# First attention: three projection banks, first scores between the last transposes, query copies on ScalarE, weight pieces at another slot

**Profile.** The page is one execution under the profiler, slowest core; times in us unless marked ns, Lnnn a source line. Parts: engine busy times, 40 slices in busy tenths (PEclk is TensorE's granted clock), DMA queues, the critical chain, the costliest instruction groups (busy, mean ns, idle before and its releaser), DMA issues. The chain is left out here.

```text
span 1810.7 us, 39194 instructions
## 1 busy us (share of the span) xinstructions
PE 1554.4 (86%) x12604; PEld 1143.3 (63%) x12605; DVE 1110.4 (61%) x1945; ACT 824.6 (46%) x1516; POOL 706.7 (39%) x521
## 2 busy tenths in 40 slices
PE   4798798897977599999999994899978599999996
PEld 1433334234337478888888881777768478888885
DVE  4687787787868634444554441888868744444443
ACT  1563654645633355555554440566754322222221
POOL 2401303104000125555554431677760045556554
PEclk9899899898985799999999995799995799999998
DMA  4321311322228245555542222200006243333333
GB/s 134 111 71 47 123 62 46 116 69 97 67 89 279 90 148 139 139 139 139 136 116 46 45 34 52 70 25 24 25 1 233 86 134 61 58 58 59 60 59 44
DMA packets 104311, 159.85 MB, mean 88 GB/s; under 512 B 10810, under 2 KB 69998, under 8 KB 104110
## 3 DMA queue, kind: packets, MB, share of 16 engines
q1 hardware_dynamic: 73007, 117.52, 19.9%
q0 software_dynamic: 29952, 40.91, 12.9%
q10 hardware_dynamic: 1279, 0.46, 0.1%
HBM read 91.49 MB, written 67.37 MB: 88 GB/s over the span
## 5 line engine op out<-in xcount | busy, mean ns | idle before, releaser
L1243 PE MATMUL e_ph<-e_zTt,weights_a 128*128 128x256 f16 x3744 | 426.7, 275 | 29.9 <-issue 27.5
L1243 PEld LDWEIGHTS e_ph<-e_zTt,weights_a 128*128 x3744 | 361.6, 98 | 94.6 <-issue 50.4
L1376 DVE TENSOR_TENSOR e_hl<-e_h,e_hh 128x512 f16<-128x512 f32 x156 | 104.5, 690 | 230.7 <-ACT e_hh L1342 230.7
L1197 POOL DMA_INDIRECT e_zt<-token_parts,slot_token x156 | 163.4, 1048 | 210.6 <-issue 198.8
L1328 ACT ACTIVATE e_h<-e_ph,e_b 128x256 f32<-128x256 f32 x312 | 130.6, 470 | 234.9 <-PE e_ph L1243 157.5
L1207 POOL DMA_INDIRECT token_rows<-e_ysb,slot_token x78 | 148.2, 1900 | 208.9 <-DVE e_ysb L1393 194.7
L1257 PE MATMUL e_pyt<-weights_b,e_hh 128*128 x1248 | 210.7, 273 | 0.7 <-DVE e_ysb L1393 0.7
L640 ACT ACTIVATE probs<-lower_banks,shift 128x1024 f32<-128x1024 f32 x128 | 137.5, 1110 | 92.1 <-PE lower_banks L500 91.7
L1207 POOL DMA_INDIRECT out_dram<-e_ysb,slot_token x78 | 124.4, 1595 | 131.0 <-DVE e_ysb L1397 107.4
L1257 PE MATMUL e_pyt<-weights_b,e_hl 128*128 x624 | 170.1, 273 | 0.0
L1367 DVE SCALAR_TENSOR_TENSOR e_g<-e_ph,e_h 128x512 f32<-128x512 f32 x78 | 53.9, 691 | 173.8 <-PE e_ph L1243 173.8
(11 more groups left out here) (228 smaller groups left out, 2847.0 us busy)
## 6 DMA issues: line engine op xcount, KB each, us to landing
weight_parts<-w_split SPq DMA_DIRECT2D x32, 512.0 KB, 3.3
weights_a<-weight_parts SPq DMA_DIRECT2D x16, 1024.0 KB, 7.5
x_sb<-in_u SPq DMA_DIRECT2D x24, 512.0 KB, 5.1
weight_parts<-x_sb SPq DMA_DIRECT2D x24, 512.0 KB, 3.4
w_raw<-in_w1T SPq DMA_DIRECT2D x16, 512.0 KB, 4.4
w_raw<-in_w2T SPq DMA_DIRECT2D x16, 512.0 KB, 4.7
weights_b<-weight_parts SPq DMA_DIRECT2D x8, 1024.0 KB, 9.5
token_parts<-x_sb SPq DMA_DIRECT2D x8, 1024.0 KB, 5.3
```

The lines of the kernel that those rows point to most:

```text
L1197: pool.indirect_dma_start(zt[:, i % 2, c, :], None, g.zrows, at).then_inc(ld[i % 2], 16)
L1243: last = pe.matmul(ph[:, q, f, :], up_w(wp, e, k, 2 * q + f), zTs[:, s, 2 * zp + k, :], start=(n == 0), stop=(n == 5))
L1376: dve.tensor_tensor(hl[:, s, 2 * q:2 * q + 2, :], src[:, q % 2], hh[:, s, 2 * q:2 * q + 2, :], ALU.subtract).then_inc(lo_done, 1)
```

**Old kernel.**

| what | value |
|---|---|
| median of 3 runs | 1813.8 us (1812.35 to 1814.16) |
| profiled execution, its own time | 1812.47 us |
| its span | 1810.7 us |
| busy: TensorE, VectorE, ScalarE, GpSimd | 1554.4, 1110.4, 824.6, 706.7 us |
| mean granted TensorE clock | 0.92 |
| copy of a query tile, VectorE (L721) | 0.416 us, 32 times |
| copy of a key tile, ScalarE (L607) | 0.605 us, 32 times |
| high part of a weight piece, ScalarE (L612) | 1.06 us, 32 times |
| exponential of a step, ScalarE (L640) | 1.11 us each |

**Task.**

```python
x = x + _L0_xattn_ref(ctx_768, _layernorm(x), mask, ...)   # x (4, 1024, 256), ctx_768 (4, 77, 192)
x = x + _L0_ffn_ref(_layernorm(x), ...)
x = x + _L1_xattn_ref(_layernorm(x), ctx_768, ...)
x = x + _L1_ffn_ref(_layernorm(x), ...)

def _L0_xattn_ref(x, latents, mask, ...):                  # x is the context, latents are the tokens
    ln = layernorm(latents, ln_l_g, ln_l_b)
    q = ln @ Wq.T
    kv = concat([layernorm(x, ...) @ Wkv.T, ln @ Wlkv.T])  # 77 + 1024 keys
    q, k, v = split_heads(...)                             # 4 heads of 64
    attn = softmax(masked((rmsnorm(q) * SCALE) @ rmsnorm(k).T))
    return (attn @ v) @ Wo.T + bo
```

**Patch.** The projections of q and k get three of the four lower banks in turn, and the transposes of z one instead of two. The first two steps of scores are issued inside the pipeline, behind the transposes of tiles 5 and 6, and their exponentials behind the copies of tiles 6 and 7. ScalarE copies queries as well as keys (`parts_out`). The four weight pieces of the pipeline move from lag 4 to lag 1 on both engines, that is, three tile steps earlier.

```diff
-        zT = [lo[:, i, 0:2 * P].rearrange("p (k t) -> p k t", k=2) for i in range(2)]
-        pqk = [lo[:, 2 + i, :] for i in range(2)]
+        zT = lo[:, 0, 0:2 * P].rearrange("p (k t) -> p k t", k=2)
+        pqk = [lo[:, 1 + i, :] for i in range(3)]
...
             def turn_z(first, l):
-                if l >= 2:
-                    pe.wait_ge(e1_done, t - 1)
+                if l >= 1:
+                    pe.wait_ge(e1_done, t)
...
             def project(first, l):
+                if l >= 3:
+                    pe.wait_ge(qk_done, t - 2)
+                    pe.wait_ge(sq_done, t - 2)
                 if l >= 2:
-                    pe.wait_ge(qk_done, t - 1)
                     pe.wait_ge(v_ev, t - 1)
-                    pe.wait_ge(sq_done, t - 1)
...
-            def scores(b, n, fresh):
+            def scores(b, n):
-                if not fresh:
+                if n >= 2:
                     pe.wait_ge(e_done, STEPS * b + n - 1)
+                else:
+                    pe.wait_ge(e1_done, TB * b + TB)
+                    pe.wait_ge(qk_done, TB * b + TB - 1 + n)
+                if n < TB:
+                    pe.wait_ge(e3_done, 2 * TB * b + 2 * max(n + 1, TB // 2))
+                if n == TB:
+                    pe.wait_ge(vc_done, 3 * b + 3)
...
                 pipeline([(lambda l: turn_z(first, l), 0, 2), (lambda l: project(first, l), 1, 2),
-                          (lambda l: turn_parts(first, l), 4, 0)])
-                pe.wait_ge(e3_act, first + TB)
-                pe.wait_ge(e3_dve, first + TB)
-                pe.wait_ge(vc_done, 3 * b + 3)
-                scores(b, 0, True)
+                          (lambda l: turn_parts(first, l), 4, 0), (lambda l: l >= TB - 2 and scores(b, l - TB + 2), 3, 0)])
...
-            def keys_out(first, l):
+            def parts_out(first, l):
                 act.wait_ge(t3_done, first + l + 1)
-                act.copy(kT[:, :, :, l * P:(l + 1) * P], t3[:, 1]).then_inc(e3_act, 1)
+                act.copy(qT[:, :, :, l * P:(l + 1) * P], t3[:, 0]).then_inc(e3_done, 1)
+                act.copy(kT[:, :, :, l * P:(l + 1) * P], t3[:, 1]).then_inc(e3_done, 1)
...
-                          (lambda l: squares(first, l), 1, 2), (lambda l: keys_out(first, l), 4, 0),
-                          (lambda l: l % 2 and weight_high(b, l // 2), 4, 0)])
+                          (lambda l: squares(first, l), 1, 2), (lambda l: parts_out(first, l), 4, 0),
+                          (lambda l: l % 2 and weight_high(b, l // 2), 1, 0),
+                          (lambda l: l >= TB - 2 and exponentials(b, l - TB + 2), 4, 0)])
...
-            def queries_out(first, l):
-                dve.wait_ge(t3_done, first + l + 1)
-                dve.tensor_copy(qT[:, :, :, l * P:(l + 1) * P], t3[:, 0]).then_inc(e3_dve, 1)
...
-                          (lambda l: queries_out(first, l), 4, 0), (lambda l: l % 2 and weight_low(b, l // 2), 4, 0)])
+                          (lambda l: norm(first, l), 2, 0), (lambda l: sums(first, l), 1, 0), (lambda l: l % 2 and weight_low(b, l // 2), 1, 0)])
```

More of the change, by code:

```diff
@@ L378, in attention0 @@
         sq_done, v_ev, ss_done, rn_done, qk_done = m.sem("l_sq"), m.sem("l_v"), m.sem("l_ss"), m.sem("l_rn"), m.sem("l_qk")
-        hi_done, lo_done, t3_done, e3_act, e3_dve = m.sem("l_hi"), m.sem("l_lo"), m.sem("l_t3"), m.sem("l_e3a"), m.sem("l_e3v")
+        hi_done, lo_done, t3_done, e3_done = m.sem("l_hi"), m.sem("l_lo"), m.sem("l_t3"), m.sem("l_e3")
         n_done, bo_done, vc_done = m.sem("l_n"), m.sem("l_bo"), m.sem("l_vc")
@@ L457, in turn_z @@
                 pe.wait_ge(z_done, t + 1)
-                if l >= 2:
-                    pe.wait_ge(e1_done, t - 1)
+                if l >= 1:
+                    pe.wait_ge(e1_done, t)
                 for k in range(2):
-                    last = pe.transpose(zT[i][:, k, :], z[:, i, k * P:(k + 1) * P], g.ident[:])
+                    last = pe.transpose(zT[:, k, :], z[:, i, k * P:(k + 1) * P], g.ident[:])
                 last.then_inc(t1_done, 1)
@@ L465, in project @@
                 t, i = first + l, l % 2
+                if l >= 3:
+                    pe.wait_ge(qk_done, t - 2)
+                    pe.wait_ge(sq_done, t - 2)
                 if l >= 2:
-                    pe.wait_ge(qk_done, t - 1)
                     pe.wait_ge(v_ev, t - 1)
-                    pe.wait_ge(sq_done, t - 1)
                 pe.wait_ge(e1_done, t + 1)
                 for k in range(2):
-                    pe.matmul(pqk[i], lnT[:, i, k, :], w[:, k, 0:2 * D], start=(k == 0), stop=(k == 1))
+                    pe.matmul(pqk[l % 3], lnT[:, i, k, :], w[:, k, 0:2 * D], start=(k == 0), stop=(k == 1))
                 for k in range(2):
@@ L481, in turn_parts @@
                 if l >= 1:
-                    pe.wait_ge(e3_act, t)
-                    pe.wait_ge(e3_dve, t)
+                    pe.wait_ge(e3_done, 2 * t)
                 for what in range(2):
@@ L541, in body @@
                 pipeline([(lambda l: turn_z(first, l), 0, 2), (lambda l: project(first, l), 1, 2),
-                          (lambda l: turn_parts(first, l), 4, 0)])
-                pe.wait_ge(e3_act, first + TB)
-                pe.wait_ge(e3_dve, first + TB)
-                pe.wait_ge(vc_done, 3 * b + 3)
-                scores(b, 0, True)
+                          (lambda l: turn_parts(first, l), 4, 0), (lambda l: l >= TB - 2 and scores(b, l - TB + 2), 3, 0)])
                 for n in range(STEPS):
                     if n % 2 == 0:
-                        scores(b, n + 1, n == 0)
+                        if n:
+                            scores(b, n + 1)
                         if n + 2 < STEPS:
-                            scores(b, n + 2, False)
+                            scores(b, n + 2)
                     values(b, n)
@@ L585, in gain_and_shift @@
                 for k in range(2):
-                    last = act.activation(lnT[:, i, k, :], zT[i][:, k, :], ACT.Identity, bias=bl[:, k:k + 1],
+                    last = act.activation(lnT[:, i, k, :], zT[:, k, :], ACT.Identity, bias=bl[:, k:k + 1],
                                           scale=gl[:, k:k + 1])
@@ L594, in squares @@
                     act.wait_ge(ss_done, 2 * t - 2)
-                act.activation(sq[:, i, :], pqk[i], ACT.Square).then_inc(sq_done, 1)
+                act.activation(sq[:, i, :], pqk[l % 3], ACT.Square).then_inc(sq_done, 1)
                 act.copy(v[:, l, :], pv[i]).then_inc(v_ev, 1)
@@ L612, in weight_high, with exponentials @@
                 act.mul(split[:, q % 2, 0, :], raw[:, q % 2, :], WS).then_inc(w_hi, 1)
+            def exponentials(b, n):
+                u, k = divmod(n, KT)
+                if k == 5:
+                    weight_high(b, 4 + u)
+                act.wait_ge(s_done, STEPS * b + n + 1)
+                if n >= 4:
+                    u4, k4 = divmod(n - 4, KT)
+                    act.wait_ge(pv_done, STEPS * b + n - 3)
+                    act.wait_ge(acc_done, TB * (UNITS * b + u4) + max(k4, 1))
+                r = rows(k)
+                if n == TB:
+                    act.wait_ge(vc_done, 3 * b + 3)
+                bias = g.shift[:, B:B + 1] if k < TB else cshift[:]
+                act.activation(pr[0:r, n % 4], sc[0:r, n % 2], ACT.Exp, bias=bias).then_inc(e_done, 1)
             def head(first):
@@ L622, in body @@
                 pipeline([(lambda l: high(first, l), 3, 0), (lambda l: gain_and_shift(first, l), 0, 2),
-                          (lambda l: squares(first, l), 1, 2), (lambda l: keys_out(first, l), 4, 0),
-                          (lambda l: l % 2 and weight_high(b, l // 2), 4, 0)])
[L625 to L640, removed]
+                          (lambda l: squares(first, l), 1, 2), (lambda l: parts_out(first, l), 4, 0),
+                          (lambda l: l % 2 and weight_high(b, l // 2), 1, 0),
+                          (lambda l: l >= TB - 2 and exponentials(b, l - TB + 2), 4, 0)])
+                for n in range(2, STEPS):
+                    exponentials(b, n)
                 if more:
@@ L705, in norm @@
                     dve.wait_ge(hi_done, t - 1)
-                dve.tensor_tensor(qk[:, i], pqk[i].rearrange("p (h d) -> p h d", d=HD0),
+                dve.tensor_tensor(qk[:, i], pqk[l % 3].rearrange("p (h d) -> p h d", d=HD0),
                                   rn[:, i, :].rearrange("p (h o) -> p h o", o=1).to_broadcast([P, 2 * H0, HD0]),
@@ L751, in body @@
                 pipeline([(lambda l: center(first, l), -1, 2), (lambda l: low(first, l), 3, 0),
-                          (lambda l: norm(first, l), 2, 0), (lambda l: sums(first, l), 1, 0),
-                          (lambda l: queries_out(first, l), 4, 0), (lambda l: l % 2 and weight_low(b, l // 2), 4, 0)])
+                          (lambda l: norm(first, l), 2, 0), (lambda l: sums(first, l), 1, 0), (lambda l: l % 2 and weight_low(b, l // 2), 1, 0)])
                 if not more:
```

**Outcome.** New time over old: 0.9959, so close to no change.

The changed kernel takes 1805.56 us (median of 7 runs, 1802.46 to 1808.21); the kernel before took 1812.83 us in its 7 runs beside them. The ratio is 0.9959, with an interval of 0.9948 to 0.9971: faster by 0.4%, or 7.3 us. The profiled execution of the changed kernel took 1807.22 us, with a span of 1805.5 us.

A forecast was written before the change was run, and what follows sets the result against it. TensorE was taken as nearly the bound, except at the seam between projection and attention. Seam gains of 3.7 us in each of four batches, 14.8 us, less 1 us for the loop, gave 1800 us, range 1792 to 1809.

The forecast's parts named there:

- The main cause of the gain: Between the last transposes of each batch: the first two scores fit there, first values near 329 to 329.5 instead of 333.17.
- The seam itself: Between projection and attention of each of four batches: about 3.7 us a batch gained, 14.8 us in all.
- the size of the loop ahead of the seam: Normalisation loop of each batch's projection: four weight pieces in the new slot; 1 us taken off the gain for it.
- some 2 us together: no gain, no loss of weight: Four weight pieces in the normalisation loop: 0.2 to 0.8 us each, against about 1.35 and 0.4 us before.
- each normalisation waits for GpSimd's root: Loop ahead of the seam: VectorE's normalisations stand 3.7 us apart, waiting for GpSimd's root of their sums, not for a bank.
- From there TensorE sets the pace: Attention from a batch's first values on: TensorE sets the pace, and later stages just move forward; no size for a loss.
- three banks should buy little: Loop ahead of the seam: three banks should buy little, as normalisations wait for GpSimd's root; no size given.
- The way to slower that was named: Normalisation loop: pieces hold it for ScalarE's 1.06 and VectorE's 1.22 us in series, 9.1 us a batch; 1828 us; slower 0.07.

**Why the prediction was right in direction and half wrong in size.**

The forecast was 1800 us (1792 to 1809), 13.8 us faster than the 1813.8 us known then; 7.3 us were measured. The main cause of the gain was the one named: the first two scores fit between the last transposes, so that attention starts sooner. With the early scores alone undone the kernel took 1811.15 us, at 0.9988 of the kernel before instead of 0.9959.

The seam itself came out as reckoned, and a little better. From a batch's last normalisation to its first values 3.7 us were to go; 4.1 us went, from 9.36 to 5.24 us on average, 16.45 us in four batches. But the early scores, which were to bring all of it, account for 2.3 us of the 4.1, so that the size came out so close is partly luck. The other 1.8 us came with the rest of the change. Which part brought it isn't shown. The pieces' slot and the banks, put back one at a time beside the early scores, left the seam at 5.3 to 5.5 and at 4.6 to 5.25 us. The query copies may have brought it: in the kernel before, three of a batch's last transposes waited 1.05 to 2.46 us for VectorE's copy of the queries. No run undid that move alone.

The step that failed is the size of the loop ahead of the seam, from a batch's first to its eighth normalisation. The prediction put a weight piece in its new slot at 0.2 to 0.8 us, "some 2 us together: no gain, no loss of weight", and took off 1 us in all. A piece cost 0.91 us. The loop had lost about 2.0 us a batch and now lost 4.0, and grew by 8.2 us over the four batches. The reckoning went by VectorE's own time, and there was room for the piece: VectorE was idle for 0.61 us at the end of a step with one. It knew that each normalisation waits for GpSimd's root, but not that the piece would make the root longer. The piece started 0.17 us ahead of it, and the root took 2.56 us instead of 1.65. With the same piece put behind two other VectorE operations, so that the root starts first, no root took more than 2.19 us, the four loops 8.2 us less, and the kernel 1797.05 us. The move of the query copies to ScalarE has a part in it: in the kernel before, such a copy stood between the sums and the piece, and the root started ahead of the piece.

A second term was missing. "From there TensorE sets the pace" is true, but not at which clock. In the third batch the granted clock had fallen to 0.50 (1.2 GHz) in the seam and stayed there through the first values, which took 3.68 us instead of 1.94; attention from first to last values grew by 4.3 us over the four batches, most (1.81 us) in this one and least (0.34 us) in the fourth, where the clock over the first 3.7 us of values was 0.90. The profile before had shown the same fall (0.62 over the seam). There, in the third batch, the slow stretch ended with the scores, at the first values (0.50 up to 333.2 us, 1.00 behind it); the earlier start moved the values into it. With useless products in the idle gaps the clock held and the kernel took 1799.58 us. Of the 4.3 us 2.1 came back in that kernel's attention steps; the second step's values now waited 0.42 us for ScalarE's exponential instead.

So the sum is 16.45 us gained at the seams, 8.2 given back in the loop, 4.3 in the attention steps that start at a low clock, and about 2.3 gained in the joints (a batch's last values to the next one's first normalisation), the start and the end: 6.2 us. In the joint ahead of the third batch the granted clock was 1.00 instead of 0.86; that this is the cause there was not tested.

That three banks should buy little was right for the time: with two again the kernel took 1805.11 us. The way to slower that was named, pieces that hold the loop for ScalarE's and VectorE's part in series, did not happen in the changed kernel: ScalarE's part was ready when VectorE came to it. With two banks it did in part: VectorE waited up to 0.87 us for ScalarE's part, and the four loops were 2.5 us longer. So the new banks kept that way shut, which the prediction did not see. The loop suffered all the same, by another way.

**What to carry to other kernels.**

When work is moved into the idle gap of one engine, look at what starts in the same moment on the engine that the loop waits for; a change of order by a fraction of a microsecond can decide whether that one is held up. A gap closed ahead of a stretch bound by TensorE gave back 4.3 of 16.45 us here, because the clock was still down when the stretch began; so read the granted clock just ahead of such a stretch in the kernel before. And a part that "has room" by its busy share may be just catching up behind a long instruction: the weight pieces put into the attention steps cost there what they saved in the loop (1816.66 us).

**What the runs showed of the hardware.**

In the changed kernel a GpSimd operation on 128x8 elements (the root) that starts 0.17 us behind a VectorE operation with two operands in SBUF (the 128x1024 weight piece, 1.22 us) took 2.55 us instead of 1.65; behind the 128x512 split (0.68 us, also two operands in SBUF) it took 2.02. In the first case its usual 1.65 us, counted back from its end at 297.05, start at 295.40: about where the piece ends (295.54 in its record, and VectorE's next instruction starts at 295.46).

The Trainium skill, page "SBUF — State Buffer", section "SBUF: two separate sides", says that VectorE and GpSimd share one pair of SBUF ports, that a VectorE operation with two SBUF inputs takes it against a GpSimd operation that reads SBUF, and that the later of the two is blocked. The 2.55 us agree with it.

The same section has the first one keep the pair for its whole instruction, on either side. Here the trace doesn't agree: in the kernel before, a weight piece that started 0.39 us behind a root, and inside its 1.65 us, took its usual 1.22 us. The timeline of GpSimd of the kernel before; the piece on VectorE started at 309.54:

```profile
309.15 1.65 POOL L667 TENSOR_TENSOR rn<-ss,neghalf 128x8 f32<-128x8 f32 x1 [1.37 <-DVE ss L699]
```

So a root that is already under way doesn't hold the piece up, while a piece under way holds up the root. What makes the difference inside the root was not tried, and a span that is recorded for GpSimd is rough.

Another GpSimd operation, the addition on 128x256 elements behind the root, comes with longer VectorE operations beside it. In the kernel before, VectorE's centring that started at 310.68, as such an addition started at 310.75, took 0.96 us; its usual time is 0.41. With two and two banks a split that started 0.32 us inside such an addition took 1.22 us instead of 0.68. VectorE, then GpSimd, of the kernel before:

```profile
310.68 0.96 DVE L690 TENSOR_SCALAR z<-x_sb,mean,rstd 128x256 f32 x1
```

```profile
310.75 0.74 POOL L671 TENSOR_TENSOR x_sb<-x_sb,bo_row 128x256 f32 x1
```
